# Contiguous row halves and a new order of loads in a two layer graph kernel on eight cores

### What does this kernel compute?

```python
h = relu(layernorm(x))                       # x 2048 x 512
x = x + (adj @ (h @ W) + bias)               # adj 2048 x 2048, W 512 x 512
h = relu(layernorm(x))
s = (adj + adj.T) * 0.5 + eye
dinv = sum(s, axis=1) ** -0.5                # where the sum is > 0
S = dinv[:, None] * s * dinv[None, :]
x = x + (adj @ S) @ h
```

### What was edited?

Both row operands lie in memory as the earlier trace rows[half][128][1024], each half contiguous. The first group is loaded and awaited in two halves between the first x tiles. GpSimd adds the first block's bias after the last low part of h. The last half of the last row tile has a buffer of its own in `late` and is issued right behind its sister, ahead of the groups for the last product. Four groups of block 3 (28 to 31) are loaded into `late` and three (25 to 27) stay in `a_raw`; the last product reads these seven there, so 25 groups are loaded for it. The z sums are copied and transposed one bank at a time, the second after two groups of the last product. Core of the diff (the callers that take their view and semaphore from the new functions are cut):

```diff
+LOADED = [(b, g) for b, g in LAST if b < NB - 1 or g == 0]
 ...
-    adj = nc.dram_tensor("adj", [N, N], FP32, kind="ExternalInput").ap()
-    adj_t_rows = nc.dram_tensor("adj_t_rows", [N, N], FP32, kind="ExternalInput").ap()
+    adj = nc.dram_tensor("adj", [NT, 2, P, HALF], FP32, kind="ExternalInput").ap()
+    adj_t_rows = nc.dram_tensor("adj_t_rows", [NT, 2, P, HALF], FP32, kind="ExternalInput").ap()
 ...
+        def tr_slot(j):
+            if j == 2 * NT - 1:
+                return late[:, 2, :], tr_last_in, 1
+            return tr_raw[:, j % TRS, :], tr_in[j % TRS], j // TRS + 1
+        def raw_slot(s):
+            i = s - (STEPS1 - 4)
+            if i >= 0:
+                return late[:, i // 2 + (i % 2) * NG, :], kept_in[i], 1
+            return a_raw[:, s % RAWS, :], raw_in[s % RAWS], s // RAWS + (s % RAWS > 0)
         def late_slot(u):
-            if u < 10:
-                return late[:, u // 2 + (u % 2) * NG, :]
-            if u < 12:
-                return late[:, 5 + (u % 2) * NG, :]
-            if u < 15:
-                return tr_raw[:, u - 12, :]
-            if u < 17:
-                return late[:, 6 + (u % 2) * NG, :]
-            if u < 19:
-                return a_raw[:, (STEPS1 - 3 + u - 17) % RAWS, :]
-            if u < 21:
-                return late[:, 7 + (u % 2) * NG, :]
-            if u < 22:
-                return a_raw[:, (STEPS1 - 1) % RAWS, :]
-            if u < 26:
-                return late[:, LATE_A + u - 22, :]
-            return late[:, LATE_T + u - 26, :]
+            b, g = LAST[u]
+            if b == NB - 1 and g > 0:
+                view, of, fills = raw_slot(NG * b + g)
+                return view, of, 16 * fills
+            u = LOADED.index((b, g))
+            if u < 5:
+                view = late[:, (10, 3, 11, 4, 12)[u], :]
+            elif u < 7:
+                view = late[:, 5 + NG * (u - 5), :]
+            elif u < 11:
+                view = tr_raw[:, u - 7, :] if u < 10 else late[:, 2, :]
+            elif u < 15:
+                view = late[:, 6 + (u - 11) // 2 + (u - 11) % 2 * NG, :]
+            elif u < 19:
+                view = late[:, LATE_A + u - 15, :]
+            else:
+                view = late[:, LATE_T + u - 19, :]
+            return view, late_in[u], 16
 ...
             def load_group(s):
-                if s >= RAWS:
+                view, of, _ = raw_slot(s)
+                if s >= STEPS1 - 4:
+                    sp.wait_ge(*step_done(STEPS1 - NG + (s - STEPS1 + 4) // 2))
+                elif s >= RAWS:
                     sp.wait_ge(*low_done(s - RAWS))
-                sp.dma_start(a_raw[:, s % RAWS, :], adj_t[s // NG, s % NG, :, :]).then_inc(raw_in[s % RAWS], 16)
+                sp.dma_start(view, adj_t[s // NG, s % NG, :, :]).then_inc(of, 16)
             def load_sum(t, h):
-                rows, cols = slice(t * P, (t + 1) * P), slice(h * HALF, (h + 1) * HALF)
-                sp.dma_start(sum_half(t, h), sum_half(t, h, adj[rows, cols])).then_inc(sum_in[SYM_BUFS[t][h]], 16)
+                sp.dma_start(sum_half(t, h), sum_half(t, h, adj[t, h, :, :])).then_inc(sum_in[SYM_BUFS[t][h]], 16)
             def load_tr(t, h):
-                rows, cols = slice(t * P, (t + 1) * P), slice(h * HALF, (h + 1) * HALF)
                 j = half_index(t, h)
-                if j >= TRS:
+                view, of, _ = tr_slot(j)
+                if TRS <= j < 2 * NT - 1:
                     sp.wait_ge(sym_added, j - TRS + 1)
-                sp.dma_start(tr_raw[:, j % TRS, :], adj_t_rows[rows, cols]).then_inc(tr_in[j % TRS], 16)
+                sp.dma_start(view, adj_t_rows[t, h, :, :]).then_inc(of, 16)
             def load_sym(t):
                 for h in range(2):
@@ -204,15 +227,17 @@
                     load_tr(t, h)
             def load_late(u):
-                b, g = LAST[u]
-                sp.dma_start(late_slot(u), adj_t[b, g, :, :]).then_inc(late_in[u], 16)
+                b, g = LOADED[u]
+                view, of, _ = late_slot(LAST.index((b, g)))
 ...
                 if c1 - c0 == 1:
+                    cols = slice(i * BW, (i + 1) * BW)
                     sp.dma_start(xb[:, c0, :], x_tiles[c0, :, :]).then_inc(x_in[i], 16)
+                    sp.dma_start(a_raw[:, 0, cols], adj_t[0, 0, :, cols]).then_inc(first_in[i], 16)
                 else:
                     sp.dma_start(xb[:, c0:c1, :], x_pairs[c0 // 2, :, :, :]).then_inc(x_in[i], 16)
-                if i > 0:
 ...
                 load_group(n + 11)
-                load_group(n + 12)
+                if b == 1:
+                    load_group(n + 12)
                 sp.wait_ge(z_added, t)
                 load_sym(t + 4)
             n = NG * (NB - 1)
             sp.wait_ge(stats_taken, 3 * BT)
             load_sym(14)
-            for i in (5, 6, 7):
+            for i in (4, 5, 6, 7):
                 load_group(n + i)
             sp.wait_ge(z_added, 9)
             load_sym(13)
@@ -266,30 +292,21 @@
             load_sum(15, 0)
             load_tr(15, 0)
             load_sum(15, 1)
-            for u in range(6):
-                sp.wait_ge(*step_done(n + u // 2))
-                load_late(u)
             load_tr(15, 1)
-            for u in range(6, 12):
-                sp.wait_ge(*step_done(n + u // 2))
+            load_late(0)
+            for u in range(1, 7):
+                sp.wait_ge(*step_done(n + 3 + (u - 1) // 2))
                 load_late(u)
             sp.wait_ge(sym_added, 2 * NT)
-            for u in range(12, 15):
+            for u in range(7, 11):
                 load_late(u)
-            sp.wait_ge(*step_done(n + 6))
-            for u in range(15, 17):
+            for u in range(11, 15):
+                sp.wait_ge(*step_done(n + 6 + (u - 11) // 2))
                 load_late(u)
-            for u in range(17, 19):
-                sp.wait_ge(*low_done(STEPS1 - 3 + u - 17))
-                load_late(u)
-            sp.wait_ge(*step_done(n + 7))
-            for u in range(19, 21):
-                load_late(u)
-            sp.wait_ge(*low_done(STEPS1 - 1))
-            for u in range(21, 26):
+            for u in range(15, 19):
                 load_late(u)
             sp.wait_ge(tw_done, NT)
-            for u in range(26, STEPS1):
+            for u in range(19, len(LOADED)):
                 load_late(u)
             for b in range(NB):
 ...
-                if b > 0:
+                if b == 0:
+                    pool.wait_ge(h_lo_ready, NT)
+                else:
                     pool.wait_ge(x1_ready, BT * b)
 ...
-            for m in range(2):
-                for t in range(NT - BT, NT):
-                    ins = add_z(t, m)
-                ins.then_inc(z_bank_done, 1)
             def turn(bank, of, ready):
                 for i in range(BT):
                     ins = nc.tensor.transpose(acc[:, bank, i * P:(i + 1) * P], of[:, i, :], identity[:, :])
                 ins.then_inc(ready, 1)
-            pe.wait_ge(x1_ready, NT)
-            for m in range(2):
+            def turn_z(m):
                 pe.wait_ge(z_copied, m + 1)
                 turn(2 + m, uppers[:, NB - 1, :, m * P:(m + 1) * P], z_turned)
+            for t in range(NT - BT, NT):
+                ins = add_z(t, 0)
+            ins.then_inc(z_bank_done, 1)
+            for t in range(NT - BT, NT - 1):
+                add_z(t, 1)
+            pe.wait_ge(x1_ready, NT)
+            turn_z(0)
+            add_z(NT - 1, 1).then_inc(z_bank_done, 1)
             for u, (b, g) in enumerate(LAST):
+                if u == 2:
+                    turn_z(1)
                 pe.wait_ge(z_ready, 1 + (g in OTHER_GROUPS))
-                pe.wait_ge(late_in[u], 16)
+                view, of, landed = late_slot(u)
+                pe.wait_ge(of, landed)
                 for k in range(GK):
                     ins = nc.tensor.matmul(acc[OWN * k:OWN * (k + 1), Y_BANK[b], :], z_own[:, GK * g + k, :],
-                                           late_slot(u)[:, k * BW:(k + 1) * BW], start=g == 0, stop=g == NG - 1)
+                                           view[:, k * BW:(k + 1) * BW], start=g == 0, stop=g == NG - 1)
 ...
-    adj, adj_t_rows = np.ascontiguousarray(adj), np.ascontiguousarray(adj.T)
+    adj, adj_t_rows = (np.ascontiguousarray(a.reshape(NT, P, 2, HALF).transpose(0, 2, 1, 3)) for a in (adj, adj.T))
```

More of the change, by code:

```diff
@@ L119, in build_program @@
         sem = nc.alloc_semaphore
+        first_in = [sem(f"first_in{k}") for k in range(GK)]
         x_in = [sem(f"x_in{i}") for i in range(len(HEAD))]
@@ L124, in build_program @@
         tr_in = [sem(f"tr_in{i}") for i in range(TRS)]
-        late_in = [sem(f"late_in{u}") for u in range(STEPS1)]
+        tr_last_in = sem("tr_last_in")
+        kept_in = [sem(f"kept_in{i}") for i in range(4)]
+        late_in = [sem(f"late_in{u}") for u in range(len(LOADED))]
         out_done = sem("out_done")
@@ L206, in load_late @@
             def load_late(u):
-                b, g = LAST[u]
```

(21 more changed lines are left out.)

### What did one profiled run look like?

The page is one execution under the profiler, slowest core; times in us unless marked ns, Lnnn a source line. Parts: engine busy times, 40 slices in busy tenths (PEclk is TensorE's granted clock), DMA queues, the critical chain, the costliest instruction groups (busy, mean ns, idle before and its releaser), DMA issues.

```text
span 331.3 us, 4187 instructions; the slowest of 8 cores (319.2 to 331.3 us)
## 1 busy us (share of the span) xinstructions
PE 295.9 (89%) x1320; PEld 209.2 (63%) x1320; DVE 177.9 (54%) x352; ACT 71.7 (22%) x111; POOL 45.9 (14%) x31
## 2 busy tenths in 40 slices
PE   7688988997949999999999999999999339989995
PEld 7566766785834867887768588685888228434331
DVE  3799997878565153788413547895133064630111
ACT  2656547500120121301202132021111020010100
POOL 0352344703500000006000000140000000000000
PEclk9799999999987999999999999999999759999998
DMA  6997699359995999790359997766799999994000
GB/s 176 317 319 210 153 162 341 134 137 276 256 298 195 262 275 223 246 301 9 127 130 270 253 228 271 247 192 190 169 233 335 357 321 339 328 325 193 16 18 32
DMA packets 23861, 73.41 MB, mean 222 GB/s; under 512 B 2336, under 2 KB 5408, under 8 KB 23840
## 3 DMA queue, kind: packets, MB, share of 16 engines
q1 hardware_dynamic: 23840, 73.15, 74.5%
HBM read 72.61 MB, written 0.52 MB: 221 GB/s over the span
## 4 chain that ended last, share of the span: by engine, by line
PE 42%; DVE 18%; DMA 17%; issue 12%; SPq 6%; ACT 4%; DVEq 1%; ACTq 0%
DMA tr_raw<-adj_t_rows 11%; PE acc L330 9%; PE acc L425 9%; PE acc L331 8%; PE acc L332 8%; PE acc L382 7%; DMA sum_raw<-adj 4%; SPq L208 3%; DVE xb L604 3%; DVE sum_raw L616 2%; DMA xb<-x 2%; DVE stats L606 2%; DVE rstd L585 2%; ACT a_hi L442 1%; SPq L192 1%
## 5 line engine op out<-in xcount | busy, mean ns | idle before, releaser
L330 PE MATMUL acc<-a_hi,h_hi 128*128 128x512 f32 x256 | 102.1, 399 | 12.1 <-DVE h_lo L558 8.6
L331 PE MATMUL acc<-a_lo,h_hi 128*128 128x512 f32 x256 | 100.5, 392 | 0.0
L332 PE MATMUL acc<-a_hi,h_lo 128*128 128x512 f32 x256 | 100.3, 392 | 0.0
L330 PEld LDWEIGHTS acc<-a_hi,h_hi 128*128 128x128 f32 x256 | 48.5, 189 | 31.7 <-issue 22.3
L540 DVE TENSOR_TENSOR a_lo<-a_raw,a_hi 128x1024 fp32r<-128x1024 f32 x24 | 30.2, 1260 | 53.1 <-ACT a_hi L442 53.1
L442 ACT CAST a_hi<-a_raw 128x1024 fp32r<-128x1024 f32 x31 | 32.3, 1046 | 115.1 <-PE acc L332 110.7
L332 PEld LDWEIGHTS acc<-a_hi,h_lo 128*128 128x128 f32 x256 | 48.5, 189 | 10.3
L331 PEld LDWEIGHTS acc<-a_lo,h_hi 128*128 128x128 f32 x256 | 48.4, 189 | 9.4
L318 POOL TENSOR_TENSOR xb<-xb,bias_sb 128x512 f32<-128x512 f32 x16 | 25.9, 1649 | 136.3 <-DVE xb L604 136.3
L616 DVE SCALAR_TENSOR_TENSOR sum_raw<-sum_raw,tr_raw 128x1024 f32<-128x1024 f32 x27 | 32.9, 1238 | 16.9 <-DMA tr_raw<-adj_t_rows 16.9
L330 PE MATMUL acc<-w_hi,t_hi 128*128 128x512 f32 x64 | 25.8, 404 | 11.6 <-DVE t_lo L598 11.6
(11 more groups left out here) (68 smaller groups left out, 205.8 us busy)
## 6 DMA issues: line engine op xcount, KB each, us to landing
a_raw<-adj_t SPq DMA_DIRECT2D x35, 512.0 KB, 6.4
tr_raw<-adj_t_rows SPq DMA_DIRECT2D x32, 512.0 KB, 11.0
sum_raw<-adj SPq DMA_DIRECT2D x27, 512.0 KB, 10.8
late<-adj_t SPq DMA_DIRECT2D x26, 512.0 KB, 18.1
xb<-x SPq DMA_DIRECT2D x7, 512.0 KB, 8.0
xb<-adj SPq DMA_DIRECT2D x5, 512.0 KB, 11.1
tr_raw<-adj_t SPq DMA_DIRECT2D x3, 512.0 KB, 10.7
sum_raw<-weight SPq DMA_DIRECT2D x4, 256.0 KB, 6.4
```

Source lines behind the costliest of these rows:

```text
L330: nc.tensor.matmul(dst, wh, mh, start=first, stop=False)
L331: nc.tensor.matmul(dst, wh, ml, start=False, stop=False)
L332: return nc.tensor.matmul(dst, wl, mh, start=False, stop=last)
```

### How long did it take before?

| | us |
|---|---|
| time, median of 3 runs | 333.38 (332.37 to 334.62) |
| the profiled execution's own time | 333.21 |
| its span, slowest core (core 1) | 331.3 |
| spans of the 8 cores | 319.2 (core 5) to 331.3 |
| TensorE matmul busy | 295.9 (89%) |
| VectorE busy | 177.9 (54%) |
| ScalarE busy | 71.7 (22%) |
| GpSimd busy | 45.9 (14%) |

### What was predicted before the run?

TensorE was taken to bound the kernel, with its waiting to be won: 333.4 - 9.1 (queue) - 2 (clock) - 2 (block 1's wait) - 1 (first group and bias) = 319.3 us. Predicted 319 us, range 314 to 326.

### What happened to the run time?

The kernel now needs 5.7% less time.

The changed kernel takes 314.13 us (median of 4 runs, 313.59 to 315.61) against 333.03 us before: a ratio of 0.943, interval 0.939 to 0.948, or 18.9 us less. The profiled execution took 315.61 us itself; its slowest core, core 3, spans 313.7 us, the others 307.4 to 313.0.

What follows compares the result with a forecast made beforehand.

Steps and rivals of the forecast that it cites:

- the place of one load in the queue: Last row tile's second half, queued behind six group loads not yet needed, causes TensorE's 11.6 us wait; moving it saves 9.1.
- 2 us for the contiguous halves: Block 1's 4.6 us wait hangs on row loads that contiguous halves may speed up; counted as 2 us.
- 9.1 us of queue leave the path: Ahead of the last product: six loads, 3.15 MB at 347 GB/s, no longer precede the half, which lands near 257.
- still waits about 2.5 us: Ahead of the last product with the weight: TensorE restarts near 261.7 and about 2.5 us of its wait remains.
- The clock behind the wait: After the last wait, nine matmuls step 0.43 us or more at a low clock; some 2 us come back.
- The seven kept groups: Seven group loads less (3.7 MB, 10.6 us of queue) only pay for starting the last product earlier, its loads still in.
- The head and the turned sums: Halved first group and later bias give up to 1 us; turning the sums in halves hides about what it adds.
- The other side: Inside block 3 a group or slot comes late, TensorE stalls and loses clock again: 335 us; chance of slower 0.02.

### Why was the prediction right, and where a term was too small?

The prediction was 319 us, range 314 to 326. The kernel took 314.13, inside the range at its very edge: the main mechanism was the one forecast, and the sum was too small by about 5 us. Taken one after the other, the edits were worth this (us):

| what | counted | measured |
|---|---|---|
| one load moved ahead of six, with the clock behind its wait | 9.1 + 2 | 11.7 (333.55 to 321.89) |
| contiguous row halves on top | 2 | 5.7 (to 316.19) |
| all the rest | up to 1 | 2.1 (to 314.13) |

**The main cause: the place of one load in the queue.** The prediction said that the longest wait, 11.6 us ahead of the last product with the weight, hangs on the second half of the last row tile, queued behind six group loads that nothing needs yet. That is shown. With this load alone moved ahead of the six, the kernel before went from 333.55 to 321.89 us, its stage from block 3 to the last product from 79.3 to 69.3 us (median of the cores), and the wait from 11.6 us to nothing on the slowest core. With contiguous halves the same move is worth 9.1 us (325.28 to 316.19). Undone in the changed kernel it costs 5.4 us (319.50). It costs less there: the six wait for steps of block 3, and the half lands 10.1 us after its issue instead of 16.2 in the kernel before (slowest cores).

**The term most too small: 2 us for the contiguous halves.** The prediction took these 2 us from the 4.6 us wait ahead of block 1's part of the product z. On top of the mended order they were worth 5.7 us (321.89 to 316.19), and the stages show all of it before mark 2 (149.4 to 143.8 us, medians of the cores); the last stage stays at 69.3 us. Layout alone took 8.3 us (333.55 to 325.28): 6.0 in the stage around block 1, where the wait fell from 4.6 to 0.7 us on the slowest cores (2.0 to 5.4 and 0.7 to 1.3 over all eight) and the granted clock from 66 to 106 us rose from 0.91 to 1.00, and 4.1 at the end, where the last wait fell from 11.6 to 5.7 us. This second part the mended order takes as well, so it is not in the 5.7 us. The rate at which loads were read went with it: over the same 40 us the DMA engines moved 282 to 293 GB/s for each full share of busy time in the three kernels with strided halves, and 313 to 328 in the five with contiguous ones (medians of the eight cores; the slowest core of the kernel before had 285). How the 5.7 us divide between the wait, the clock and the pace of the loads was not separated. Undone in the changed kernel, the layout costs 6.0 us (320.12).

**The wait: "9.1 us of queue leave the path", and TensorE "still waits about 2.5 us".** Nothing of the wait was left. The 9.1 us are the bytes of the six loads over the measured rate, taken off the landing with the issue left where it was. The bytes were right: with the load moved alone it landed 7.1 us after its issue instead of 16.2, which is 9.1 us less (slowest cores, one profiled execution of each kernel). The issue was missed. Counted from the start of block 3's bias, the half was issued 36.2 us later before and 32.9 us later with the load moved, and landed at 52.4 and 40.0: 12.4 us sooner, against a wait of 11.6. In the kernel before, the buffer that the half needs had come free at 246.5 us, but SyncE was issuing the sixth of the group loads until 249.83. Only the slowest core shows this. The other seven issued the half at 32.9 us in both kernels, as soon as its buffer was free, and their waits of 3.0 to 9.1 us fell to 0.8 or less. The sister half, issued ahead of the six, also kept VectorE waiting (3.2 us) on that one core only. Why its SyncE took 11.5 us for the six loads, where the others took 6.1 to 9.7, is open.

**The clock behind the wait: the size right, the condition lucky.** The prediction counted 2 us. Before, nine matmuls step from 270.81 to 274.99, 4.2 us; the same nine take 2.0 us in the changed kernel, at 0.23 us each, and the granted clock from 250 to 275 us is 1.00 instead of 0.73. That 0.43 us is the step at 1.2 GHz and 0.23 at 2.4. But the prediction gave these 2 us back with 2.5 us of the wait still there. A wait that short did cost the clock elsewhere: after 2.8 us on core 3 of the kernel with the layout alone the matmuls stepped 0.43 us, and after 2.6 us on core 1 of the changed kernel with the half behind six loads the first steps took 0.23 to 0.30 us and the later ones 0.43. Core 5 of the kernel before waited 3.0 us and kept 1.00. So the 2 us came back because the whole wait went; with 2.5 us of it left that was not sure. The Trainium skill says in "TensorE: Matmul & The Clock Gate", Part 1, that the gate knows a half and a full rate and nothing between, 426.7 and 215.7 ns from start to start for 512 columns; the 0.43 us here agrees, and the 0.23 us is some 5% longer.

**The seven kept groups: not needed to have the loads in.** The prediction gave them no microsecond of their own, only the task of having the loads in for a product that starts sooner. Even that was not needed: with all 32 groups still loaded, and order and layout mended, the last product waited for no load on any core and the kernel took 316.19 us. What the kept groups add beyond that is at most a part of the 2.1 us that the rest is worth; no run leaves them out alone.

**The head and the turned sums: about as counted.** "Up to 1 us" stood for the halved first group and the later bias; putting both back alone cost 1.5 us (315.63), which the spread does not separate from nothing. Turning the sums in halves was called a draw: the stage before the last product is 1.2 us shorter than with order and layout alone, the product 0.7 longer.

**The other side.** A slot or group that comes late in block 3 would have stalled TensorE again. It did not: on the slowest core of the changed kernel matmuls filled the 20 us from 230 and the 25 us from 250 without a gap.

### What carries over to other kernels?

In a queue that serves in order, ask of each load when its data is needed, and what stands ahead of it that is needed later: here one line moved gave 11.7 us of 18.9. When loads are taken from ahead of an urgent one, look at its issue as well as its landing: bytes over rate gave the 9.1 us between the two, and missed 3.3 us in which the buffer was free and the issuing engine still busy with the loads ahead. A change in layout is best priced on top of the other edits, stage by stage: it took 8.3 us alone and 5.7 once the order was mended. And a sum that gives back clock should say what happens if a short wait stays.

### What did the runs show of the hardware?

Half rows of 4 KB at a pitch of 8 KB were read more slowly by all 8 cores at once than the same bytes in one piece. Per full share of busy time from 66 to 106 us, the medians of the eight cores are 282 to 293 GB/s in three kernels with such rows and 313 to 328 in five without; single cores spread from 265 to 312 and from 295 to 341. From 236 to 246 us, with the engines busy nearly all the time, the kernel before moved 272 GB/s and the one that differs in layout alone 314 (medians; 224 and 305 on the slowest cores). Group loads, contiguous in both, share these stretches, so the rate of the strided rows by themselves is not isolated. The profiled cores carried the same 23,861 packets in both kernels, with the same counts under 512 B, 2 KB and 8 KB, so it is not their number. The Trainium skill, in "DMA: Bandwidth & Descriptors", section "Latency and other measured facts", has 207 GB/s at a row pitch of 512 KiB and 103 at 4 MiB, for copies between HBM tensors in rows of 16 KiB, and advises a padded pitch or tiles laid out contiguously. Its advice agrees with the 8.3 us here; the loss here stands at a pitch of 8 KB. Whether 8 KB is slow by itself or only with eight cores reading the same matrices was not tried.

To issue a load took SyncE longer in some places than in others: the six group loads of 512 KB took 0.75 to 4.6 us each to issue on the slowest core of the kernel before, where seven row halves had been issued just ahead of them, and the twelve issued in a row with the order mended 0.33 to 1.3 us each on its slowest core. What holds an issue was not tried.
